# Differential attention, 128-query tiles: one reciprocal for a pair of tiles and both maps, transposition at a lag of five steps, quarter (0, 2) evicted by VectorE

**Profiler page.** The page is one execution under the profiler, slowest core; times in us unless marked ns, Lnnn a source line. Parts: engine busy times, 40 slices in busy tenths (PEclk is TensorE's granted clock), DMA queues, the critical chain, the costliest instruction groups (busy, mean ns, idle before and its releaser), DMA issues. The chain is left out here.

```text
span 4681.5 us, 110925 instructions
## 1 busy us (share of the span) xinstructions
PE 4518.5 (97%) x32592; PEld 3406.9 (73%) x32592; DVE 3404.7 (73%) x7046; ACT 3302.1 (71%) x4730; POOL 2599.3 (56%) x3291
## 2 busy tenths in 40 slices
PE   7999799999999999999999999999989999999989
PEld 6888566666666666666666666666668999997767
DVE  4444499999999999999999999999974232321115
ACT  3333399999999999999999999999972121211111
POOL 2222388888888888888888888888860000000110
PEclk9999899999999999999999999999999999998999
DMA  8565588788878888887887887888862101016968
GB/s 280 199 206 188 167 172 164 159 169 172 164 162 175 165 162 167 173 163 159 176 165 163 167 175 161 162 174 168 161 139 76 40 27 40 27 40 190 281 202 293
DMA packets 523060, 748.43 MB, mean 160 GB/s; under 512 B 133364, under 2 KB 341236, under 8 KB 520961
## 3 DMA queue, kind: packets, MB, share of 16 engines
q0 software_dynamic: 89984, 356.88, 39.3%
q1 hardware_dynamic: 411904, 365.73, 27.1%
q10 hardware_dynamic: 21120, 25.17, 1.6%
HBM read 281.50 MB, written 160.71 MB: 94 GB/s over the span
## 5 line engine op out<-in xcount | busy, mean ns | idle before, releaser
L729 ACT ACTIVATE attend_p<-attend_p,attend_nmax 128x2048 f32<-128x2048 f32 x1024 | 2055.9, 2008 | 26.6 <-DVE attend_p L761 26.6
L637 PE MATMUL attend_p_s<-attend_k,attend_q 128*128 (+1 forms) x4096 | 1476.2, 442 | 71.6 <-DVE attend_p L761 25.3
L761 DVE TENSOR_SCALAR_CACHE_REDUCE attend_p<-attend_p_s,attend_low 128x1024 f32<-128x1024 f32 x1024 | 1310.0, 1279 | 65.3 <-PE attend_p_s L637 53.3
L657 PE MATMUL attend_p_t<-attend_ident,attend_p 128*128 128x128 f32 x8192 | 1340.8, 276 | 13.5 <-DMA attend_p<-attend_p 9.4
L657 PEld LDWEIGHTS attend_p_t<-attend_ident,attend_p 128*128 128x128 f32 x8192 | 984.2, 140 | 420.5 <-issue 236.4
L761 DVE TENSOR_SCALAR_CACHE_REDUCE attend_p<-attend_p_s 128x1024 f32<-128x1024 f32 x1024 | 1249.1, 1220 | 31.8 <-PE attend_p_s L637 31.6
L720 ACT ACTIVATE attend_aT<-attend_p_t 128x512 f32<-128x512 f32 x1536 | 893.2, 600 | 28.0 <-PE attend_p_t L657 14.7
L637 PEld LDWEIGHTS attend_p_s<-attend_k,attend_q 128*128 128x128 f32 x4096 | 625.1, 191 | 252.0 <-DVE attend_p L761 147.7
L834 POOL TENSOR_TENSOR attend_p<-attend_p 128x512 f32<-128x512 f32 x512 | 806.0, 1574 | 0.0
L828 POOL TENSOR_SCALAR attend_p<-attend_p,attend_coef 128x1536 f32<-128x1536 f32 (+1 forms) x512 | 683.5, 1335 | 107.4 <-POOL attend_coef L823 107.4
L671 PE MATMUL attend_p_o<-attend_aT,attend_v 128*32 128x256 f32 x8192 | 548.2, 385 | 1.0 <-ACT attend_o_sb L745 1.0
(11 more groups left out here) (169 smaller groups left out, 6814.2 us busy)
## 6 DMA issues: line engine op xcount, KB each, us to landing
attend_p<-attend_p POOLq DMA_DIRECT2D x256, 768.0 KB, 6.1
attend_p<-attend_p POOLq DMA_DIRECT2D x256, 512.0 KB, 4.8
attend_k<-kd SPq DMA_DIRECT2D x256, 256.0 KB, 4.5
attend_q<-qd SPq DMA_DIRECT2D x2048, 32.0 KB, 3.9
qd<-project_both SPq DMA_DIRECT2D x64, 512.0 KB, 2.8
kd<-project_both SPq DMA_DIRECT2D x64, 512.0 KB, 2.8
experts_ewg<-in_wge SPq DMA_DIRECT2D x32, 704.0 KB, 6.6
experts_ewu<-in_wue SPq DMA_DIRECT2D x32, 704.0 KB, 7.9
```

The costliest lines, as they stand in the source:

```text
L637: last = pe.matmul(p_s[n % 2][:, c * 512:(c + 1) * 512], q[t][:, n // 2, :], k[:, bass.ds((i // BPB) % 2, 1), n // 2, at:at + 512].rearran ...
L657: last = pe.matmul(p_t[n % 2][:, c, :], p[s][0][:, at:at + P], ident[:, :], start=True, stop=not twice, is_transpose=True)
L729: act.activation(p[s][m][:, :], p[s][m][:, :], ACT.Exp, bias=nmax[:, t, m:m + 1], scale=-1.0, accum_out=sums[:, t, m:m + 1]).then_inc(expd, 1)
L761: dve.tensor_scalar(p[s][m][:, at:at + HALF], p_s[n % 2][:, :], -1.0, low[:, t, m:m + 1] if n % 2 else HUGE, ALU.mult, ALU.min, accum_out= ...
```

**Timings so far.**

- time, median of 3 runs: 4682.08 us (4676.4 to 4684.88)
- profiled execution, its own time: 4683.1 us
- span in the profile: 4681.5 us
- 1400 to 2100 us, inside attend: ScalarE busy: 695.53 us
- same: TensorE matmuls busy: 685.68 us
- same: VectorE busy: 683.36 us
- same: GpSimd busy: 576.93 us
- same: granted TensorE clock: 1.00

**Computes.**

```python
attn1 = jax.nn.softmax(jnp.einsum('bhqd,bhkd->bhqk', q1, k1) / scale, axis=-1)
attn2 = jax.nn.softmax(jnp.einsum('bhqd,bhkd->bhqk', q2, k2) / scale, axis=-1)
out = jnp.einsum('bhqk,bhkd->bhqd', attn1 - lam * attn2, v)
```

**Change tried.** The reciprocal of the map 2 sums (one for each tile, two steps behind) and that of the map 1 sums (one for each pair of tiles) become one of 128x4, issued in odd steps. The sums and reciprocals get a slot for each of the eight tiles in flight. TURN, MEET, MET and LEAVE each grow by one, so the products with v and the fold change between odd and even steps together with the transposed tiles. Quarter 2 of tile 0 of each four is evicted by VectorE, between lift 2 and the output multiplication of that step.

```diff
-TURN, MEET, MET, LEAVE = 4, 6, 7, 8
-
-DVE_READS = [(t, 0) for t in range(TPB)]
+TURN, MEET, MET, LEAVE = 5, 7, 8, 9
+
+DVE_READS = [(0, 0), (0, 2), (1, 0), (2, 0), (3, 0)]
...
-        sums = sb("sums", [P, TPB, 2])
-        recip = sb("recip", [P, TPB])
+        sums = sb("sums", [P, SLOTS_P, 2])
+        inverse = sb("inverse", [P, SLOTS_P, 2])
...
-                if t % 2 == 0 and meets:
+                if t % 2 and meets:
                     meet(meets[0], meets[1] // 2, 0)
                     meet(meets[0], meets[1] // 2, 1)
-                if t % 2 and met:
+                if t % 2 == 0 and met:
...
-                if t % 2 == 0 and left:
+                if t % 2 and left:
                     fold_o(left[0], left[1] // 2)
...
+                if old and (old[1], 2) in ACT_READS:
+                    read(old[0], old[1], 2)
                 if old:
-                    read(old[0], old[1], 2)
                     read(old[0], old[1], 3)
...
+            def read(i, t, n):
+                dve.wait_ge(turned, (i * 4 + t) * 4 + n + 1)
+                dve.tensor_copy(aT[t // 2][:, 4 * n:4 * n + 4, (t % 2) * P:(t % 2 + 1) * P], p_t[n % 2][:, :, :]).then_inc(read_dve, 1)
+
...
                 if here:
                     lift(*here, 0)
-                if exped:
-                    dve.wait_ge(expd, (exped[0] * 4 + exped[1]) * 2 + 2)
-                    dve.reciprocal(recip[:, exped[1]:exped[1] + 1], sums[:, exped[1], 1:2]).then_inc(recipd, 1)
+                if s % 2 and whole:
+                    j, at = whole[1] // 2, whole[2]
+                    dve.wait_ge(expd, (whole[0] * 4 + 2 * j + 1) * 2 + 2)
+                    if not isinstance(whole[0], int) or whole[0] >= 2:
+                        dve.wait_ge(o_ready, whole[0] * 2 + j - 3)
+                        dve.wait_ge(coefs, whole[0] * 8 + 4 * j - 12)
+                    dve.reciprocal(inverse[:, at:at + 2, :], sums[:, at:at + 2, :]).then_inc(recipd, 1)
                 if old:
-                    dve.wait_ge(turned, (old[0] * 4 + old[1]) * 4 + 1)
-                    ot = old[1]
-                    dve.tensor_copy(aT[ot // 2][:, 0:4, (ot % 2) * P:(ot % 2 + 1) * P], p_t[0][:, :, :]).then_inc(read_dve, 1)
+                    read(old[0], old[1], 0)
                 if here:
                     lift(*here, 1)
                     lift(*here, 2)
-                if s % 2 == 0 and left:
...
+                if old and (old[1], 2) in DVE_READS:
+                    read(old[0], old[1], 2)
+                if s % 2 and left:
...
-                if s % 2 and whole:
...
-                    dve.reciprocal(keep[:, whole[2] // TPB, j, :], sums[:, 2 * j:2 * j + 2, 0]).then_inc(kept, 1)
                 if here:
                     lift(*here, 3)
...
-                pool.wait_ge(recipd, n + 1)
-                pool.tensor_tensor(coef[:, t:t + 1], coef1[:, :], recip[:, t:t + 1], ALU.mult).then_inc(coefs, 1)
+                pool.wait_ge(recipd, i * 2 + t // 2 + 1)
+                pool.tensor_tensor(coef[:, t:t + 1], coef1[:, :], inverse[:, s, 1:2], ALU.mult).then_inc(coefs, 1)
```

More of the change, by code:

```diff
@@ L526, in attend @@
         nmax = sb("nmax", [P, TPB, 2])
-        sums = sb("sums", [P, TPB, 2])
-        recip = sb("recip", [P, TPB])
+        sums = sb("sums", [P, SLOTS_P, 2])
+        inverse = sb("inverse", [P, SLOTS_P, 2])
         coef1 = sb("coef1", [P, 1])
         coef = sb("coef", [P, TPB])
-        keep = sb("keep", [P, 2, 2, 2])
         o_sb = sb("o_sb", [P, 2 * P])
@@ L542, in attend @@
         recipd = sem("recipd")
-        summed = [sem(f"summed{t}") for t in range(TPB)]
-        turned, read_dve, read_act, av_done, o_read, folded, o_ready, kept = map(
-            sem, ("turned", "read_dve", "read_act", "av_done", "o_read", "folded", "o_ready", "kept"))
+        summed = [sem(f"summed{s}") for s in range(SLOTS_P)]
+        turned, read_dve, read_act, av_done, o_read, folded, o_ready = map(
+            sem, ("turned", "read_dve", "read_act", "av_done", "o_read", "folded", "o_ready"))
         o_slot = [sem(f"o_slot{j}") for j in range(2)]
@@ L591, in loads @@
                                      vd[bass.ds(v_head, 1), :, :, :].rearrange("o p t d -> (o p) (t d)")).then_inc(v_in, 16)
-                    if t % 2 == 0:
+                    if t % 2:
                         done = tile_of(i, t, TPB + LEAVE)
@@ L648, in turn @@
                 elif n == (2 if t in DOUBLE else 1):
-                    pe.wait_ge(summed[t], i * 16 + 16)
+                    pe.wait_ge(summed[s], (i // 2) * 16 + 16)
                 if n >= 2:
@@ L668, in meet @@
                     pe.wait_ge(*reads(i, 2 * j + 1, 3))
-                    pe.wait_ge(*reads(i, 2 * j, 0))
+                    pe.wait_ge(*reads(i, 2 * j + 1, 0))
                 for c in range(4):
@@ L725, in exp @@
                 act.wait_ge(lifted, (i * 4 + t) * 4 + 2 * m + 2)
-                if m == 0 and t % 2 == 0 and (not isinstance(i, int) or i):
-                    act.wait_ge(kept, i * 2 - 2 + t // 2 + 1)
-                    act.wait_ge(coefs, i * 8 - 8 + 2 * t + 4)
+                if m == 0 and t % 2 == 0 and (not isinstance(i, int) or i >= 2):
+                    act.wait_ge(recipd, i * 2 + t // 2 - 3)
+                    act.wait_ge(coefs, i * 8 + 2 * t - 12)
                 act.activation(p[s][m][:, :], p[s][m][:, :], ACT.Exp, bias=nmax[:, t, m:m + 1], scale=-1.0,
-                               accum_out=sums[:, t, m:m + 1]).then_inc(expd, 1)
+                               accum_out=sums[:, s, m:m + 1]).then_inc(expd, 1)
             def step(i, s):
@@ L739, in step @@
                     exp(*last, 1)
+                if old and (old[1], 2) in ACT_READS:
+                    read(old[0], old[1], 2)
                 if old:
-                    read(old[0], old[1], 2)
                     read(old[0], old[1], 3)
-                if s % 2 and met:
+                if s % 2 == 0 and met:
                     act.wait_ge(av_done, met[0] * 2 + met[1] // 2 + 1)
@@ L762, in lift @@
                                   ALU.mult, ALU.min, accum_out=(nmax if n % 2 else low)[:, t, m:m + 1]).then_inc(lifted, 1)
+            def read(i, t, n):
+                dve.wait_ge(turned, (i * 4 + t) * 4 + n + 1)
+                dve.tensor_copy(aT[t // 2][:, 4 * n:4 * n + 4, (t % 2) * P:(t % 2 + 1) * P], p_t[n % 2][:, :, :]).then_inc(read_dve, 1)
             def step(i, s):
-                here, exped, whole, old, left = (tile_of(i, s, b) for b in (0, 2, 3, TURN, LEAVE))
+                here, whole, old, left = (tile_of(i, s, b) for b in (0, 3, TURN, LEAVE))
                 if here:
                     lift(*here, 0)
-                if exped:
-                    dve.wait_ge(expd, (exped[0] * 4 + exped[1]) * 2 + 2)
-                    dve.reciprocal(recip[:, exped[1]:exped[1] + 1], sums[:, exped[1], 1:2]).then_inc(recipd, 1)
+                if s % 2 and whole:
[5 more added lines that the diff above has]
+                    dve.reciprocal(inverse[:, at:at + 2, :], sums[:, at:at + 2, :]).then_inc(recipd, 1)
                 if old:
-                    dve.wait_ge(turned, (old[0] * 4 + old[1]) * 4 + 1)
-                    ot = old[1]
-                    dve.tensor_copy(aT[ot // 2][:, 0:4, (ot % 2) * P:(ot % 2 + 1) * P], p_t[0][:, :, :]).then_inc(read_dve, 1)
+                    read(old[0], old[1], 0)
                 if here:
@@ L777, in step @@
                     lift(*here, 2)
-                if s % 2 == 0 and left:
-                    j = left[1] // 2
+                if old and (old[1], 2) in DVE_READS:
+                    read(old[0], old[1], 2)
+                if s % 2 and left:
+                    j, at = left[1] // 2, left[2]
                     dve.wait_ge(folded, left[0] * 2 + j + 1)
-                    dve.wait_ge(kept, left[0] * 2 + j + 1)
+                    dve.wait_ge(recipd, left[0] * 2 + j + 1)
                     dve.wait_ge(o_slot[j], left[0] * 16 + 16)
-                    dve.tensor_tensor(o_out[j][:, :, :], p_f[:, :, :],
-                                      keep[:, left[2] // TPB, j, :].rearrange("p (c a) -> p c a", a=1).broadcast_to([P, 2, DH]), ALU.mult)\
+                    dve.tensor_tensor(o_out[j][:, :, :], p_f[:, :, :], inverse[:, at:at + 2, 0:1].broadcast_to([P, 2, DH]), ALU.mult)\
                        .then_inc(o_ready, 1)
-                if s % 2 and whole:
[L787 to L790, removed]
-                    dve.reciprocal(keep[:, whole[2] // TPB, j, :], sums[:, 2 * j:2 * j + 2, 0]).then_inc(kept, 1)
                 if here:
@@ L819, in scale @@
                 stand(pool, passed)
-                pool.tensor_tensor(coef1[:, :], sums[:, t, 0:1], lamb[:, bass.ds(h, 1)], ALU.mult).then_inc(coefs, 1)
+                pool.tensor_tensor(coef1[:, :], sums[:, s, 0:1], lamb[:, bass.ds(h, 1)], ALU.mult).then_inc(coefs, 1)
                 pool.wait_ge(coefs, 2 * n + 1)
-                pool.wait_ge(recipd, n + 1)
```

(5 more changed lines are left out.)

**Effect.** The edit cost 2.8% of the run time.

The changed kernel takes 4808.56 us in the median (4805.99 to 4835.51, 4 runs) against 4683.48 us before (4676.4 to 4687.97, 4 runs). The ratio is 1.0283, with a 95% interval of 1.0266 to 1.0300: slower by 125 us.

The account below looks back on a forecast made before the run. Bound: the loop of lifts and score halves between VectorE and TensorE. The copy's 0.35 us less 0.12 for reciprocals gives 0.23 us in 128 iterations, some 29 us, taken as 20 to 25: 4704 us, between 4662 and 4726.

Parts of the forecast that it names:

- the loop of lifts and score halves between VectorE and TensorE: In attend, VectorE's lifts and TensorE's score halves wait on each other; claimed to be the bound.
- slack on ScalarE: In attend, ScalarE looks like the limit at 695.5 of 700 us, but its evictions wait for TensorE.
- The strongest way to the other side: ScalarE holds the loop through late-freed transposition buffers; one eviction less returns up to 60 us, about 4650 us; faster: 0.28.
- The quarter: VectorE's added 0.67 us copy between lift 2 and lift 3 of a fold step; about 0.35 us left over.
- The dropped reciprocals: Even steps lose reciprocals of 0.16 us; TensorE lets VectorE gain some 0.06 us in two steps of four.
- The sum of 29 us for 128 iterations: Over attend's 128 iterations, 0.35 - 0.12 = 0.23 us each, claimed to cost some 29 us.
- Shading it to 20 to 25 us: The total over 128 iterations was lowered since part of the copy may hide behind unseen waits.
- The drain of about 3 us: At the end of attend, the later transposition adds one step, about 3 us.
- The step that failed: The later transposition was claimed to leave GpSimd's distance as it was and add only about 3 us of drain.

**Why the prediction was wrong.**

The prediction said 4704 us, slower by 20 to 25 us; measured are 4808.56 us, slower by 125. It had the direction and nearly the time of the undisturbed steps, which make 27 of the 125 us at most, and it missed the main cause altogether.

The main cause is SyncE's queue of loads. Once a head SyncE waits for the last product with the old v before it loads the new one, and the change puts this product a step later (`MET` 7 to 8). SyncE stood 6.7 us there before and 11.9 us after. Behind it are four q loads and two k loads a tile, which with the stores among them took SyncE 6.0 us to issue on average where an undisturbed step takes 5.7 us, so it stays late for tiles 9 to 11, and TensorE stands still until q is there. The whole pipeline stops with it. With the k loads alone moved four tiles on, out of this stretch, the changed kernel took 4741.3 us, 61 us above the 4680.4 us of the kernel before beside it, so that 64 of the 125 us are gone. Holding SyncE about as long in the kernel before (13.0 us a head, in two waits), with v loaded as early as ever and nothing else changed, took it from 4683.9 to 4831.0 us.

The second part is v itself. With the k loads moved, TensorE still waited about 1 us a head for v; with v loaded once for all heads (and the heads after the first computed with it) the kernel took 4706.2 us, 22 us above the kernel before beside it. The difference between 61 and 22 is 39 us. The load of v took 5.1 us from issue to landing instead of 2.7, because GpSimd's accumulating DMA of the odd tile now starts 0.54 us ahead of it, where before it started 0.55 us behind. With that DMA put behind v again, v landed after 2.7 us. But that alone gained nothing (4808.4 us), since TensorE then waited longer for the late q: the two waits are not additive.

The Trainium skill, "DMA: Bandwidth & Descriptors", says in its section on the anatomy of one DMA (told there for GpSimd's path) that a wait on a semaphore happens on the issuing sequencer before dispatch. The traces agree: SyncE's queue shows the 11.9 us at the load of v, and nothing behind it is issued in that time. The same page, under "Issuing engines are not separate DMA queues", says that DMAs of all issuing engines run on the same 16 DMA engines and interleave. That agrees with 5.1 us for v behind the accumulating DMA and 2.7 us ahead of it.

The third part is what the prediction was about, point by point:

- The bound was taken to be the loop of lifts and score halves between VectorE and TensorE, with slack on ScalarE. This held. One eviction less on ScalarE gave nothing back, and with the quarter put back on ScalarE the kernel took 4769.5 us, 39 us less than with it on VectorE. The strongest way to the other side, that ScalarE holds the loop, did not happen.
- The quarter was to cost 0.35 us in an iteration. Measured: 22.95 us with it on VectorE and 22.62 with it on ScalarE, 0.33 us.
- The dropped reciprocals were to give back 0.12 us, as TensorE's fourth half ends just before its lift. Measured: 22.62 us with the quarter on ScalarE, for 22.74 before, 0.12 us. The sum is right by luck: the forecast had it in the two steps with the doubled transposition, 0.06 us each, and these together went from 11.13 to 11.10 us. The other 0.09 us came in the two fold steps (11.61 to 11.52), where nothing had been forecast.
- The sum of 29 us for 128 iterations stands beside 22 us in the run without stalls (v loaded once): there the time from the first lift to the last was 2937.5 us, for 2915.7 before. Shading it to 20 to 25 us was a guess that happened to meet this. The drain of about 3 us was named and left out of the sum; from the last lift to the last output multiplication it took 28.4 us in the changed kernel and 22.7 before, 5.7 us or one step more.
- The step that failed is this sentence: "The later transposition leaves GpSimd's distance as it was and adds one step to the drain, about 3 us." It looked at the producer of the transposed tile and at the end of the stage. It did not ask who else waits for something that moved. `MET` moved the product that frees v, v has one buffer, and its load stands in an ordered queue with other loads behind it.

The trace of before held the facts for this. SyncE's own waits showed 195 us at the load of v, in 29 times. Its queue (start, duration, operation) ran on from the load of v at 2039.37 us without a wait over the q and k loads of four tiles:

```profile
2040.04 3.69 SPq L583 DMA_DIRECT2D attend_q<-qd  x4
2044.37 0.94 SPq L570 DMA_DIRECT2D attend_k<-kd  x2
2045.90 0.42 SPq L601 DMA_DIRECT2D od<-attend_o_out  x1
2046.60 4.23 SPq L583 DMA_DIRECT2D attend_q<-qd  x4
...
2064.39 3.59 SPq L583 DMA_DIRECT2D attend_q<-qd  x4
```

The four groups from 2040.04 to 2064.39 us take 6.1 us each, more than a step of 5.7 even then; how many us of delay this queue could bear was not read from it. The waits of the computing engines in this trace show no load of q or v, as these were in time, so only SyncE's queue could have told it.

What stays open: the exact share of v and q in the 103 us of stalls (125 less 22) is not a property of either, as v early at an unchanged total (4808.4 us) shows; 64 and 39 us are what goes when one is taken away after the other in this order. Whether the k loads cost SyncE's time or slowed the transfers of q is not separated either. The hold of SyncE in the kernel before cost 147 us where 60 to 100 were expected; it was 1.1 us longer in sum than in the changed kernel, and why it costs 22 us more is not shown. That 0.21 us behind the accumulating DMA costs v only 0.3 us and 0.54 us costs it 2.4 us was seen in these kernels and not varied further.

**What to carry to other kernels.**

When a stage of a software pipeline moves by a step, list every wait on its semaphores, those of the engine that issues loads too, and ask what stands behind each wait in that engine's program. A load that must wait for a buffer with a deadline of one step should have few loads behind it that are due soon: here a change of only which tiles carry the k loads was worth 64 us of 4809. And when every engine gets less busy while the clock stays, as here, look at the waits for DMA and at the queue of the issuing engine before any engine's own sum.

**What the runs showed of the hardware.**

- A load of 256 KB took 2.7 us from issue to landing when it was issued 0.55 us ahead of an accumulating SBUF-to-SBUF DMA, 3.0 us when 0.21 us behind it, and 5.1 us when 0.54 us behind it.
- SyncE's issue of one q load of 32 KB took 597 ns in the median (563 to 1701 ns, 666 of them), so four in the median are 2.4 us of a step of 5.7 us. In the stalled stretch the four of a tile took 2.9 to 4.7 us, without a wait of SyncE between them. What makes a single issue take up to 1.7 us is not shown.
